# Row maxima of an attention kernel: two full-array products replaced by a pair of 64-row products

## The chip, the cores and the metric

The program runs on all 8 cores of one Trainium2 chip. Each core computes one image of a batch of eight, with its own copy of the weights; the cores exchange nothing. The metric is the device time in microseconds of the slowest core. A core has TensorE (matmuls from SBUF into PSUM), VectorE, ScalarE and GpSimd (element-wise work), and SyncE, which issues most DMAs here. The engines run side by side and wait for each other through semaphores.

## The reference, cut to what matters

```python
# x: (8, 512, 32, 32); 8 heads share one key and one value projection of width 64
def _L0_conv_ref(x, query_proj, key_proj, value_proj, out_proj):
    rx = x.reshape(B, C, -1).transpose(0, 2, 1)
    q = jnp.einsum('bnd,hkd->bnhk', rx, query_proj)
    k = jnp.einsum('bmd,dk->bmk', rx, key_proj)
    attn = jax.nn.softmax(jnp.einsum('bnhk,bmk->bnhm', q, k), axis=-1)
    v = jnp.einsum('bmd,dv->bmv', rx, value_proj)
    o = jnp.einsum('bnhm,bmv->bnhv', attn, v)
    return jnp.einsum('bnhv,dhv->bnd', o, out_proj).reshape(s)

x = x + _L0_conv_ref(_gn(x), ...)   # attention over 1024 pixels, 8 heads
x = x + _L1_conv_ref(_gn(x), ...)   # 3x3 convolution, factored through rank 128
```

All is fp32. The softmax needs, for every query (a pixel of a head), a number near the maximum of its 1024 scores, so that the exponentials stay in range; any number near it does, as it cancels in the quotient.

## The kernel before

**Numbers in two parts.** TensorE multiplies fp32r values (rounded fp32). Where full precision is wanted an operand is kept as a rounded high part and a low part, and a product is the sum of three matmuls: high x high, low x high, high x low (`three_pass`, L277 to L279).

**Tiling.** A core's 8192 queries are cut into 16 sub-units s of 512 (`SUBS`), those of the last two being halves of two heads. Each sub-unit takes 4 steps k (`STEPS`), and g = 4 s + k counts the steps. In a step two key tiles of 128 are done:

- `scores(g, 0)` and `scores(g, 1)`: two matmuls each (L773, L780), into a double PSUM bank `st`. The first multiplies `ka` (rows 0 to 63 the high keys, rows 64 to 127 the low keys) by `qa` (the high queries in both row halves). The second multiplies `kb` (the high keys, and below them a row of ones) by `qb` (the low queries, and in row 64 the negated row maximum): 65 rows of the array.
- ScalarE takes the exponential twice, once to `pf` (full, L635) and once to `ph` (rounded, L638). `ph` has two buffers and waits for the outputs of two steps ago. VectorE (`low`, L1031) and GpSimd (L506) each subtract one half to get the low part `pl`.
- `outputs(g - 2, i)` for i = 0, 1: three matmuls each (L795, L796, L799) of `ph` and `pl` with the values, into `ob`. They run two steps behind the scores (`LAG`).

**The maxima.** The exponentials of sub-unit s need its maxima first. `max_scores(s, n)` (L762) makes one of eight tiles: 128 queries (every fourth column of `qa`, as stationary operand; every second in the last two sub-units) against 512 keys of `ka`, 128 rows deep, so that high and low keys both enter. VectorE's `reduce_max` (L1106) takes the maximum along the keys, `join_max` (L1113) the one of both key halves, and SyncE copies it by DMA into the row of `qb`. The tiles n = 2t and 2t + 1 are the two key halves of one query tile t.

**The ring.** A PSUM tile `ring` of two banks is used in turn by the maxima and by the query projections (12 matmuls, `QUERIES_AT`, after the last outputs of steps (3,3), (5,3), (7,3), (9,3), (11,3)), later also by other products. `ring_items` is their written order; an item waits until the item two places ahead of it was read (`ring_bank_free`). After a projection, ScalarE makes the high queries, VectorE the low ones (`queries_low`), and SyncE spreads them by DMA into `qa` and `qb`.

**The order.** Everything is written out by hand. `ahead_tiles(s, k)` says which maxima are made in a step: tiles of sub-unit s + 1 in k = 0, 1, 2 (two, three and one), and the first two of s + 2 in k = 3. The PE loop puts them singly between the scores and the halves of the outputs; VectorE's loop reduces one ahead of `low` (where `ahead_early` says so) and the others behind it. Sub-unit 0's maxima and the first two of sub-unit 1 are made in the head of the program, between projections, where also the values are transposed by eight products of 64 rows (L878). Near the end small products spread reciprocals (L889, full array, and L896, 64 columns).

## Time and profile before

| | |
|---|---|
| median of 3 runs | 293.95 us (293.47 to 294.77) |
| the profiled execution | 292.7 us, of which 290.9 are the span of its slowest core |
| spans of the 8 cores | 288.2 to 290.9 us |
| PE matmuls | 280.0 us busy, x1225 |
| DVE (VectorE) | 212.8 us busy |
| ACT (ScalarE) | 170.3 us busy |
| POOL (GpSimd) | 155.4 us busy |
| maxima, L762 | 120 matmuls into the ring, 8 into other banks |
| reductions, L1106 | 120 of 683 ns on the ring |

The profile is of one execution, on its slowest core. PE is the row of matmuls and PEld that of weight loads, which overlap matmuls. Matmuls are pipelined: a record lasts about 0.39 us, but the next one starts 0.23 us after it; so the distance of two starts is what a matmul costs. "Idle before" with an arrow names what ended an engine's wait; "issue" is idle time for which the profile shows no wait.

### The profile page before, as it was taken

The numbers are of one execution on the slowest core, as the hardware profiler recorded it, in microseconds if no ns is written. First come the engines' busy times: TensorE is split into PE (matmuls) and PEld (weight loads), VectorE is DVE, ScalarE is ACT, GpSimd is POOL, SyncE is SP. The second block draws the span as 40 slices with busy tenths as digits, with TensorE's granted clock in tenths as the row PEclk, the third lists the DMA queues.
The fourth block names the chain that finished last, engine by engine and source line by source line (L and its number), as shares of the span: only waits on it lengthen the run. The fifth ranks groups of instructions, "written<-read, shape, count | busy, mean of one in ns | idle before, by whom it ended". The sixth has DMA issues, their size and how long they took to land.

```text
span 290.9 us, 3698 instructions; the slowest of 8 cores (288.2 to 290.9 us)
## 1 busy us (share of the span) xinstructions
PE 280.0 (96%) x1225; PEld 228.9 (79%) x1225; DVE 212.8 (73%) x345; ACT 170.3 (59%) x208; POOL 155.4 (53%) x136
## 2 busy tenths in 40 slices
PE   7799999999999999999999999999999999989994
PEld 5577877878888888888888878888888888767893
DVE  1887899898768868985995887578766959575053
ACT  1484576676857767776775767555544884124001
POOL 5394357776625575772866566284343798041001
PEclk9759999999999999999999999999999999999999
DMA  6990130022004005002310400220000000000034
GB/s 166 305 296 0 32 80 0 3 67 62 19 25 104 18 1 127 3 19 54 74 21 2 126 1 21 70 59 21 0 1 18 1 20 0 0 0 3 0 146 145
DMA packets 14371, 15.35 MB, mean 53 GB/s; under 512 B 7952, under 2 KB 8976, under 8 KB 14224
## 3 DMA queue, kind: packets, MB, share of 16 engines
q1 hardware_dynamic: 14080, 14.85, 19.3%
q8 instruction: 10, 0.16, 0.3%
q10 hardware_dynamic: 272, 0.26, 0.3%
q14 instruction: 9, 0.07, 0.1%
HBM read 7.41 MB, written 2.13 MB: 33 GB/s over the span
## 4 chain that ended last, share of the span: by engine, by line
PE 87%; DVE 7%; DMA 3%; issue 1%; ACT 1%; SPq 0%; DVEq 0%
PE ring L762 10%; PE st L773 10%; PE st L780 10%; PE ob L799 9%; PE ob L795 9%; PE ob L796 9%; PE ring L277 4%; PE ring L278 4%; PE ring L279 4%; DMA x<-x 2%; DVE pl L1031 2%; PE st L831 2%; DVE nmax L1106 1%; PE st L277 1%; PE st L1016 1%; PE st L278 1%
## 5 line engine op out<-in xcount | busy, mean ns | idle before, releaser
L506 POOL TENSOR_TENSOR pl<-pf,ph 128x512 fp32r<-128x512 f32 x64 | 84.9, 1330 | 71.4 <-ACT ph L638 69.3
L1106 DVE TENSOR_REDUCE nmax<-ring 128x1 f32<-128x512 f32 x120 | 80.0, 683 | 19.0 <-PE ring L762 17.6
L638 ACT ACTIVATE ph<-st 128x1024 fp32r<-128x1024 f32 x64 | 65.6, 1025 | 35.9 <-PE ob L799 35.9
L635 ACT ACTIVATE pf<-st 128x1024 f32<-128x1024 f32 x64 | 65.8, 1028 | 19.5 <-PE st L780 13.1
L1031 DVE TENSOR_TENSOR pl<-pf,ph 128x512 fp32r<-128x512 f32 x64 | 69.6, 1089 | 0.7 <-ACT ph L638 0.3
L773 PE MATMUL st<-qa,ka 128*128 128x512 f32 x128 | 51.0, 398 | 0.0
L780 PE MATMUL st<-qb,kb 65*128 65x512 f32 x128 | 50.9, 397 | 0.0
L799 PE MATMUL ob<-pl,v 128*128 128x512 f32 x128 | 50.4, 394 | 0.4 <-DVE pl L1031 0.4
L795 PE MATMUL ob<-ph,v 128*128 128x512 f32 x128 | 50.6, 395 | 0.0
L796 PE MATMUL ob<-ph,v 128*128 128x512 f32 x128 | 50.2, 392 | 0.0
L762 PE MATMUL ring<-ka,qa 128*128 128x512 f32 x120 | 48.8, 410 | 1.2 <-DVE nmax L1106 1.2
L762 PEld LDWEIGHTS ring<-ka,qa 128*128 128x128 f32 x120 | 35.1, 294 | 8.4 <-DVE nmax L1106 3.6
L799 PEld LDWEIGHTS ob<-pl,v 128*128 128x128 f32 x128 | 24.0, 188 | 6.6 <-DVE pl L1031 0.9
L796 PEld LDWEIGHTS ob<-ph,v 128*128 128x128 f32 x128 | 24.1, 188 | 5.5
L780 PEld LDWEIGHTS st<-qb,kb 65*128 65x128 f32 x128 | 24.2, 189 | 5.2
L773 PEld LDWEIGHTS st<-qa,ka 128*128 128x128 f32 x128 | 24.3, 190 | 3.8
L795 PEld LDWEIGHTS ob<-ph,v 128*128 128x128 f32 x128 | 24.3, 190 | 2.7 <-issue 0.2
L471 POOL TENSOR_TENSOR onorm<-osum,rbc 64x512 f32<-64x512 f32 x14 | 21.2, 1514 | 8.7 <-DVE otl L1218 6.6
L555 ACT ACTIVATE xh<-x,n_gm 128x512 fp32r<-128x512 f32 x16 | 10.6, 712 | 12.0 <-DVE n_gm L1047 12.0
L1035 DVE BATCH_NORM_STATS2 n_stats<-x 128x6 f32<-128x512 f32 x16 | 10.7, 687 | 7.3 <-DMA x<-x 7.2
L545 POOL TENSOR_TENSOR x<-pf,x 128x256 f32<-128x256 f32 x2 | 1.4, 738 | 20.5 <-ACT pf L677 20.5
L831 PE MATMUL st<-v 128*128 128x512 f32 x24 | 10.6, 596 | 1.8 <-POOL v L409 1.8
(198 smaller groups left out, 384.1 us busy)
## 6 DMA issues: line engine op xcount, KB each, us to landing
qa<-qs SPq DMA_DIRECT2D x28, 128.0 KB, 2.9
x<-x SPq DMA_DIRECT2D x4, 512.0 KB, 7.1
qb<-qs SPq DMA_DIRECT2D x14, 128.0 KB, 2.5
rbc<-bounce SPq DMA_DIRECT2D x14, 128.0 KB, 3.4
out<-x SPq DMA_DIRECT2D x7, 256.0 KB, 2.2
wo_raw<-out_w SPq DMA_DIRECT2D x1, 1024.0 KB, 15.8
pf<-query_w SPq DMA_DIRECT2D x1, 768.0 KB, 12.5
core_raw<-core_w SPq DMA_DIRECT2D x1, 576.0 KB, 13.7
```

The lines of the kernel that those rows point to most:

```text
L471: pool.tensor_tensor(onorm[rows, :], osum[0:64, t % 2, :], rbc[0:64, t % 2, :], ALU.mult).then_inc(o_norm, 1)
L506: pool.tensor_tensor(pl[:, g % 2, cols], pf[:, g % 2, cols], ph[:, g % 2, cols].bitcast(F32), ALU.subtract).then_inc(low_pool, 1)
L635: act.activation(pf[:, g % 2, :], scores, ACT.Exp).then_inc(exp_full, 1)
L638: act.activation(ph[:, g % 2, :], scores, ACT.Exp).then_inc(exp_hi, 1)
L762: pe.matmul(ring_bank(item), max_queries(s, t), ka[:, half(j)], start=True, stop=True).then_inc(ring_made, 1)
L773: pe.matmul(bank, ka[:, m * P:(m + 1) * P], sub_queries(qa, slice(0, P), s), start=True, stop=False)
L780: mm = pe.matmul(bank, kb[0:65, m * P:(m + 1) * P], sub_queries(qb, slice(0, KD + 1), s), start=False, stop=True)
L795: pe.matmul(bank, v1[:, m, :], ph[:, g % 2, cols], start=(m == 0), stop=False)
L796: pe.matmul(bank, v2[:, m, :], ph[:, g % 2, cols], start=False, stop=False)
L799: mm = pe.matmul(bank, v1[:, m, :], pl[:, g % 2, cols], start=False, stop=(m == MT - 1))
L1031: return dve.tensor_tensor(dst, full, high.bitcast(F32), ALU.subtract).then_inc(s, 1)
L1106: dve.tensor_reduce(nmax2[:, t, j:j + 1], ring_bank(item), AX.X, ALU.max, negate=True).then_inc(max_read, 1)
```

## The change

The maxima of sub-units 1 to 15 are made in pairs. `max_pair(s, n)` issues two matmuls one behind the other: rows 0 to 63 of `qa` against the high keys in rows 0 to 63 of `ka`, keys 0 to 511, into one ring bank; and rows 64 to 127 of `qa` (the same queries again) against the high keys in rows 64 to 127 of `kb`, keys 512 to 1023, into the other. Each uses 64 rows of the array, and the low keys don't enter. So `kb` now holds the high keys in rows 64 to 127, ones in row 0 and zeros between; `qb` holds the low queries in rows 64 to 127, the negated maximum in row 0 and zeros between, and the second score matmul takes 128 rows. Both ring banks must be free before a pair. `ahead_pairs` gives one pair per step (two in the first), always right behind the scores; VectorE reduces one half ahead of `low` and the other behind. The first pair of sub-unit s + 2 is made in k = 2 and no longer in k = 3. Sub-unit 0 keeps its full products.

```diff
-        def ahead_tiles(s, k):
-            if s == 0 and k < 2:
-                return [(1, n) for n in ((2, 3, 4), (5, 6))[k]]
-            if k == 3:
-                return [(s + 2, n) for n in (0, 1) if s + 2 < SUBS]
-            return [(s + 1, n) for n in ((2, 3), (4, 5, 6), (7,))[k] if s + 1 < SUBS]
+        def ahead_pairs(s, k):
+            pairs = {0: [(1, 4)], 1: [(1, 6)], 2: [(2, 0)], 3: [(2, 2)]}[k]
+            if (s, k) == (0, 0):
+                pairs = [(1, 2), (1, 4)]
+            return [(s + d, n) for d, n in pairs if s + d < SUBS]
...
-                row = sub_queries(qb, slice(KD, KD + 1), s).bitcast(F32)
+                row = sub_queries(qb, slice(0, 1), s).bitcast(F32)
...
-            pool.memset(kb[:].bitcast(F32), 1.0).then_inc(consts_ready, 1)
-            pool.wait_ge(consts_ready, 8)
+            pool.memset(kb[0:KD].bitcast(F32), 0.0).then_inc(consts_ready, 1)
+            pool.memset(qb[0:KD].rearrange("p a b n -> p (a b n)").bitcast(F32), 0.0).then_inc(consts_ready, 1)
+            pool.wait_ge(consts_ready, 9)
+            pool.memset(kb[0:1].bitcast(F32), 1.0).then_inc(consts_ready, 1)
+            pool.wait_ge(consts_ready, 10)
...
+            def max_pair(s, n):
+                t = n // HALVES
+                for j in range(HALVES):
+                    ring_bank_free(("max", s, n + j))
+                if n == 0 and s == 1:
+                    pe.wait_ge(q0_hi, 3)
+                    pe.wait_ge(kb_done, HALVES)
+                if n == 0 and s >= 2:
+                    for a in range(2) if s == BROKEN else (s % 2,):
+                        pe.wait_ge(q_spread[a], s // 2 * 32)
+                for j, keys in enumerate((ka, kb)):
+                    rows = slice(j * KD, (j + 1) * KD)
+                    pe.matmul(ring_bank(("max", s, n + j)), max_queries(s, t, rows), keys[rows, half(j)],
+                              start=True, stop=True).then_inc(ring_made, 1)
...
-                mm = pe.matmul(bank, kb[0:65, m * P:(m + 1) * P], sub_queries(qb, slice(0, KD + 1), s),
+                mm = pe.matmul(bank, kb[:, m * P:(m + 1) * P], sub_queries(qb, slice(0, P), s),
...
-                if ahead and ahead_early(s, k):
-                    max_scores(*ahead.pop(0))
+                for item in ahead:
+                    max_pair(*item)
```

TensorE, one step with k = 0 in the loop. `st` are the scores, `ob` the outputs, `ring` the maxima. Before:

```order
L773 MATMUL st<-qa,ka 128x512 [waits exp_hi]
L780 MATMUL st<-qb,kb 128x512 [waits max_row,ql_spread]
L773 MATMUL st<-qa,ka 128x512
L780 MATMUL st<-qb,kb 128x512
L762 MATMUL ring<-ka,qa 128x512 [waits max_read]
L795 MATMUL ob<-ph,v1 128x512 [waits exp_hi]
L796 MATMUL ob<-ph,v2 128x512
L799 MATMUL ob<-pl,v1 128x512 [waits low_dve]
L795 MATMUL ob<-ph,v1 128x512
L796 MATMUL ob<-ph,v2 128x512
L799 MATMUL ob<-pl,v1 128x512 [waits low_pool]
L762 MATMUL ring<-ka,qa 128x512 [waits max_read]
```

And now, the same step (line numbers are those of the changed kernel: L780 and L787 the scores, L769 the pair, L802 to L806 the outputs):

```order
L780 MATMUL st<-qa,ka 128x512 [waits exp_hi]
L787 MATMUL st<-qb,kb 128x512 [waits max_row,ql_spread]
L780 MATMUL st<-qa,ka 128x512
L787 MATMUL st<-qb,kb 128x512
L769 MATMUL ring<-ka,qa 128x512 [waits max_read]
L769 MATMUL ring<-kb,qa 128x512
L802 MATMUL ob<-ph,v1 128x512 [waits exp_hi]
L803 MATMUL ob<-ph,v2 128x512
L806 MATMUL ob<-pl,v1 128x512 [waits low_dve]
L802 MATMUL ob<-ph,v1 128x512
L803 MATMUL ob<-ph,v2 128x512
L806 MATMUL ob<-pl,v1 128x512 [waits low_pool]
```

The two maxima, which stood apart with their own waits, now stand together behind one wait.

TensorE at the start of the loop, from the second scores of step (0,0) on. Before, single maxima, three in a row once:

```order
L780 MATMUL st<-qb,kb 128x512
L762 MATMUL ring<-ka,qa 128x512 [waits max_read] x3
L773 MATMUL st<-qa,ka 128x512 [waits exp_hi]
L780 MATMUL st<-qb,kb 128x512
L773 MATMUL st<-qa,ka 128x512
L780 MATMUL st<-qb,kb 128x512
L762 MATMUL ring<-ka,qa 128x512 [waits max_read]
L795 MATMUL ob<-ph,v1 128x512 [waits exp_hi,v_lo]
```

And now:

```order
L787 MATMUL st<-qb,kb 128x512
L769 MATMUL ring<-ka,qa 128x512 [waits max_read]
L769 MATMUL ring<-kb,qa 128x512
L769 MATMUL ring<-ka,qa 128x512 [waits max_read]
L769 MATMUL ring<-kb,qa 128x512
L780 MATMUL st<-qa,ka 128x512 [waits exp_hi]
L787 MATMUL st<-qb,kb 128x512
L780 MATMUL st<-qa,ka 128x512
L787 MATMUL st<-qb,kb 128x512
L769 MATMUL ring<-ka,qa 128x512 [waits q0_spread,max_read]
L769 MATMUL ring<-kb,qa 128x512
```

Two pairs follow each other with nothing between, and a third, of sub-unit 2, stands after the scores of step (0,2).

VectorE, from the reciprocals of a step k = 3 to the low part of the step k = 2 behind it. `pl` is the low part, `nmax2` a reduction, `nmax` the join. Before:

```order
L1208 RECIPROCAL rect<-sumt 128x4 [waits rec_stored,sums_turned]
L1106 TENSOR_REDUCE nmax2<-ring 128x1 [waits max_done,ring_made]
L1106 TENSOR_REDUCE nmax2<-ring 128x1 [waits ring_made] x2
L1031 TENSOR_TENSOR pl<-pf,ph 128x512 [waits av_made,exp_hi,exp_full]
L1106 TENSOR_REDUCE nmax2<-ring 128x1 [waits ring_made] x2
L1031 TENSOR_TENSOR pl<-pf,ph 128x512 [waits av_made,exp_hi,exp_full]
L1106 TENSOR_REDUCE nmax2<-ring 128x1 [waits ring_made] x3
L1113 TENSOR_REDUCE nmax<-nmax2 128x4 [waits max_row,max_read]
L1031 TENSOR_TENSOR pl<-pf,ph 128x512 [waits av_made,exp_hi,exp_full]
```

And now:

```order
L1211 RECIPROCAL rect<-sumt 128x4 [waits rec_stored,sums_turned]
L1111 TENSOR_REDUCE nmax2<-ring 128x1 [waits ring_made] x2
L1036 TENSOR_TENSOR pl<-pf,ph 128x512 [waits av_made,exp_hi,exp_full]
L1111 TENSOR_REDUCE nmax2<-ring 128x1 [waits ring_made] x2
L1036 TENSOR_TENSOR pl<-pf,ph 128x512 [waits av_made,exp_hi,exp_full]
L1111 TENSOR_REDUCE nmax2<-ring 128x1 [waits ring_made]
L1118 TENSOR_REDUCE nmax<-nmax2 128x4 [waits max_row,max_read]
L1111 TENSOR_REDUCE nmax2<-ring 128x1 [waits max_done,ring_made]
L1036 TENSOR_TENSOR pl<-pf,ph 128x512 [waits av_made,exp_hi,exp_full]
```

Of two reductions in a row the first is now the second half of one pair and the other the first half of the next, so every low part lies between the two halves of a pair.

## Rows read from the trace of the kernel before

**Rows 1.** The page, busy time by engine: us, share of the span, count.
```profile
PE 280.0 (96%) x1225; PEld 228.9 (79%) x1225; DVE 212.8 (73%) x345; ACT 170.3 (59%) x208; POOL 155.4 (53%) x136
```
**Rows 2.** Sums by window: stretch, its length, busy per engine, clock, DMA.
```profile
36.00:236.00 200.00, 198.39 (x852) 164.31 (x851) 157.91 (x244) 137.23 (x153) 119.54 (x93) 1.00 0.16 37
```
**Rows 3.** Timeline, PE, one step: start us, length us, engine, line, what.
```profile
69.45 0.40 PE L773 MATMUL st<-qa,ka 128*128 128x512 f32 x1
...
72.24 0.40 PE L773 MATMUL st<-qa,ka 128*128 128x512 f32 x1
```
**Rows 4.** Waits view: who waited for whom; us, times, longest.
```profile
PEld ring L762 <- DVE nmax L1106: 3.6, 8, 0.9
...
PEld ob L799 <- DVE pl L1031: 0.9, 1, 0.9
```
**Rows 5.** Source view of L762's weight loads: ns min/median/max; all, then from 205 us.
```profile
L762 PEld LDWEIGHTS ring<-ka,qa x120: 192/308/311, 35.1 to 225.2; 128*128 128x128 f32 x120
...
L762 PEld LDWEIGHTS ring<-ka,qa x12: 193/194/196, 205.0 to 225.2; 128*128 128x128 f32 x12
```
**Rows 6.** Timeline, PEld and PE, a maximum that waited for its bank.
```profile
53.06 0.31 PEld L762 LDWEIGHTS ring<-ka,qa 128*128 128x128 f32 x1 [0.32 <-DVE nmax L1106]
...
53.53 0.39 PE L795 MATMUL ob<-ph,v 128*128 128x512 f32 x1
```
**Rows 7.** Timeline, PE and PEld, into the 64-row transposes L878 and out.
```profile
32.16 0.40 PE L762 MATMUL st<-ka,qa 128*128 128x512 f32 x1
32.49 0.57 PEld L878 LDWEIGHTS ob<-ident,osum 64*128 64x128 f32 x8 [0.25 <-issue]
32.98 0.22 PE L878 MATMUL ob<-ident,osum 64*128 64x64 f32 x1
33.13 0.19 PEld L277 LDWEIGHTS ob<-xh,wqh 128*128 128x128 f32 x1
33.24 0.19 PEld L278 LDWEIGHTS ob<-xh,wql 128*128 128x128 f32 x1
33.47 0.40 PE L278 MATMUL ob<-xh,wql 128*128 128x512 f32 x1
```
**Rows 8.** Timeline, PE and PEld, into L889 (full array) and L896 (64 columns).
```profile
239.53 0.39 PE L799 MATMUL ob<-pl,v 128*128 128x512 f32 x1
239.54 0.53 PEld L889 LDWEIGHTS ob<-ident,osum 128*128 128x128 f32 x3
...
242.76 0.39 PE L799 MATMUL ob<-pl,v 128*128 128x512 f32 x1
243.08 0.30 PEld L896 LDWEIGHTS ob<-ident,core_raw 128*64 128x64 f32 x3 [0.35 <-issue]
```
**Rows 9.** Timeline, PE and DVE, the end of a query projection.
```profile
83.13 0.39 PE L279 MATMUL ring<-xl,wqh 128*128 128x512 f32 x1
...
84.18 0.69 DVE L1031 TENSOR_TENSOR qs<-ring,qs 128x512 fp32r<-128x512 f32 x1 [2.20 <-ACT qs L550]
```
**Rows 10.** Timeline, POOL and PE, before the first products.
```profile
4.17 0.95 POOL L426 MEMSET kb<- 128x1024 f32 x1
...
9.40 0.35 PE L686 MATMUL ob<-n_ms,neg_avg 128*128 128x2 f32 x2 [2.12 <-DVE n_ms L1041]
```
**Rows 11.** Timeline of SyncE's issues; then the page's DMA issues, last number us to landing.
```profile
87.40 0.60 SPq L359 DMA_DIRECT2D qa<-qs  x1
...
qa<-qs SPq DMA_DIRECT2D x28, 128.0 KB, 2.9
```
**Rows 12.** Timeline, PE and DVE, maximum to low part; source view of the low parts.
```profile
50.00 0.40 PE L762 MATMUL ring<-ka,qa 128*128 128x512 f32 x1
50.43 0.69 DVE L1106 TENSOR_REDUCE nmax<-ring 128x1 f32<-128x512 f32 x1 [0.48 <-PE ring L762]
51.04 1.37 DVE L1031 TENSOR_TENSOR pl<-pf,ph 128x512 fp32r<-128x512 f32 x1
...
L1031 DVE TENSOR_TENSOR pl<-pf,ph x64: 678/993/1777, 40.2 to 245.3; 128x512 fp32r<-128x512 f32 x64
```

More of the change, by code:

```diff
@@ L212, in build_program @@
         out_stored = sem("out_stored")
-        def ahead_tiles(s, k):
-            if s == 0 and k < 2:
-                return [(1, n) for n in ((2, 3, 4), (5, 6))[k]]
-            if k == 3:
-                return [(s + 2, n) for n in (0, 1) if s + 2 < SUBS]
-            return [(s + 1, n) for n in ((2, 3), (4, 5, 6), (7,))[k] if s + 1 < SUBS]
-        def ahead_early(s, k):
-            return not (k == 3 and s % 2 == 0)
+        def ahead_pairs(s, k):
[3 more added lines that the diff above has]
+            return [(s + d, n) for d, n in pairs if s + d < SUBS]
         FIRST_MAXIMA = 2 * QT
@@ L240, in build_program @@
             for k in range(STEPS):
-                ring_items += [("max",) + item for item in ahead_tiles(s, k)]
+                ring_items += [("max", t, n + j) for t, n in ahead_pairs(s, k) for j in range(HALVES)]
                 for kind, at in (("queries", QUERIES_AT), ("project", PROJECT_AT), ("partial", PARTIAL_AT),
@@ L302, in sub_queries, with max_queries @@
             return t[rows, (s // 2) % 2, :, (s % 2) * BLK:(s % 2 + 1) * BLK]
-        def max_queries(s, t):
+        def max_queries(s, t, rows=slice(0, P)):
             if s < BROKEN:
-                return qa[:, (s // 2) % 2, s % 2, t::QT]
-            return qa[:, (s // 2) % 2, t // 2, (s % 2) * BLK + t % 2:(s % 2 + 1) * BLK:2]
+                return qa[rows, (s // 2) % 2, s % 2, t::QT]
+            return qa[rows, (s // 2) % 2, t // 2, (s % 2) * BLK + t % 2:(s % 2 + 1) * BLK:2]
         def half(j):
@@ L603, in _ @@
             for j in range(HALVES):
-                hi(kb[0:KD, half(j)], kv_bank[j][0:KD, :], kb_done)
+                hi(kb[KD:P, half(j)], kv_bank[j][0:KD, :], kb_done)
             for rows in (slice(0, KD), slice(KD, P)):
@@ L871, in _ @@
                         pe.wait_ge(k_lo_pool, 1)
-                    max_scores(s, n)
+                    if s == 0:
+                        max_scores(s, n)
+                    elif n == 0:
+                        max_pair(s, n)
                 else:
@@ L901, in _ @@
                 s, k = g // STEPS, g % STEPS
-                ahead = ahead_tiles(s, k)
+                ahead = ahead_pairs(s, k)
                 if g < G and g != 1:
@@ L907, in _ @@
                 if g == 0:
-                    for _ in range(2):
-                        max_scores(*ahead.pop(0))
+                    max_pair(*ahead.pop(0))
                     for i in range(2):
                         scores(1, i)
-                if ahead and ahead_early(s, k):
-                    max_scores(*ahead.pop(0))
+                for item in ahead:
+                    max_pair(*item)
                 if g == LAG:
                     pe.wait_ge(v_lo, 1)
-                for i in range(2):
-                    if g >= LAG:
+                if g >= LAG:
+                    for i in range(2):
                         outputs(g - LAG, i)
-                    if ahead and (i == 1 or k != 0):
-                        max_scores(*ahead.pop(0))
-                while ahead:
-                    max_scores(*ahead.pop(0))
                 if (s, k) in QUERIES_AT:
@@ L1092, in first_queries_low @@
                 dve.wait_ge(q0_hi, 2 * a + 1)
-                lo(tokens(qb[0:KD, 0, a, :]), pixels(ring_bank(("queries", 0))[rows]), tokens(qa[rows, 0, a, :]), q0_lo)
+                lo(tokens(qb[KD:P, 0, a, :]), pixels(ring_bank(("queries", 0))[rows]), tokens(qa[rows, 0, a, :]), q0_lo)
             def z_low(p):
@@ L1195, in _ @@
                     g = s * STEPS + k
-                    ahead = ahead_tiles(s, k)
-                    if ahead and ahead_early(s, k):
+                    ahead = [(t, n + j) for t, n in ahead_pairs(s, k) for j in range(HALVES)]
+                    if ahead:
                         reduce_max(*ahead.pop(0))
-                    if s + 1 < SUBS and k == 2:
-                        join_max(s + 1)
                     if 1 <= g <= G:
@@ L1210, in _ @@
                         reduce_max(*item)
+                    if s + 1 < SUBS and k == 1:
+                        join_max(s + 1)
                     if (s, k) == (0, 1):
```

13 lines of the change are left out of this document (4 added, 9 removed).

## The prediction

> **What bounds the kernel now.** I read the page's busy table first: TensorE has work in 96% of the span, VectorE in 73% [rows 1]. A busy TensorE can still be a waiting one, so the second view is the sums over 36 to 236 us, the attention loop: 198.4 of 200 us busy at a granted clock of 1.00 [rows 2]. The third is the timeline of one step. From 69.45 to 72.24 us the engine starts twelve matmuls, one per 0.233 us, with no gap [rows 3]. So in the loop the time is the number of matmuls times 0.233, whatever a matmul computes: a round of two sub-units is 8 x 12 + 12 (queries) = 108 matmuls, 25.2 us. VectorE, ScalarE and GpSimd have slack and enter only through a wait. The waits view puts 3.6 us on weight loads of the maxima (L762) that waited for VectorE's reductions [rows 4].
>
> The reader should see two more things. The weights of a maximum are read with a stride of four elements, and such a load lasts 308 ns, against 194 in the last sub-units where the stride is two [rows 5]. It costs nothing as long as it runs under the matmul before it. Where it could not, because L762 had to wait, the next matmul starts 0.47 us after the load and not 0.23 [rows 6]: the bare strided load costs 0.23 us.
>
> **What the change does to TensorE.** 120 full-array maxima become 60 pairs of 64-row products. If the two halves of the array work side by side, a pair takes one pitch and 60 x 0.233 = 14 us go. That holds only if the way into the 64-row shape and out of it is free. Every pair stands between full-array matmuls, so there are 60 ways in and 60 out.
>
> The trace has this very switch once, at the transposes of the values (L878, 64 rows). The matmul before them starts at 32.16 and the first 64-row weight load only at 32.49, marked "issue": it waited for nothing the profile shows [rows 7]. So the way in costs 0.33 us from the last full matmul's start to the next load's start. On the way out the last transpose starts at 32.98, the first full load at 33.13 and its successor at 33.24; the next matmul after it stands at 33.47. With about 0.06 us for the short transpose itself (eight loads in 0.57) the emptying takes 0.09, and the bare load of unit stride 0.11 before its matmul. That this is the shape and not the plain fp32 type or the wait is shown by a control: the fp32 products of L889 use the full array and wait for a semaphore too, and their load starts at 239.54, under the matmul of 239.53; L896 is fp32 as well but 64 columns wide, and its load starts 0.32 after the matmul ahead, again "issue" [rows 8]. Both changes of shape cost the same.
>
> The Trainium skill speaks against the change in the same way: "TensorEngine Tiling (Array Packing)", section Tiling Modes, Key Properties, says that changing the tiling mode, not merely the tile, drains the engine; the trace agrees with its 0.32 to 0.33 us.
>
> The time from the matmul X ahead of a pair to the matmul Y behind it is then:
> - 0.32 from X's start until the array is empty [rows 7, 8];
> - L, the bare strided load of the first half; nothing hides it now. Not shown for 64 rows. Upper bound 0.23, the 128-row load [rows 6]; lower bound 0.12, half of it, as 64-row loads of unit stride follow each other every 0.06 against 0.11 for the full one [rows 7];
> - d, by which the second half starts later. Nothing in the trace has two row halves at work. Bounds 0 (load and product side by side) and 0.23 (one behind the other, a pitch);
> - 0.32, the second product and its emptying, taken as the first term;
> - 0.11, the bare load of Y [rows 7].
>
> That is 0.75 + L + d: at least 0.87, at most 1.21. Two of the four corners, (0.23, 0) and (0.12, 0.12), give 0.98 to 0.99, and I take 0.98. Before, X to Y is three pitches, 0.70. So a pair costs 0.28 us net: the 0.233 saved is in it. The eight pairs of sub-units 14 and 15 have stride two, with L about 0.11, and cost 0.16. **52 x 0.28 + 8 x 0.16 = 15.9 us.**
>
> **The other edits.** (a) A pair needs both ring banks free. After a query projection one bank is freed by the low queries, which end on VectorE at 84.18 + 0.69 = 84.87, for a last query matmul started at 83.13 [rows 9]. Before, the first maximum used the other bank and the second came six outputs later. Now the pair comes after four score matmuls; its load could start at 83.13 + 0.23 + 3 x 0.233 + 0.32 = 84.38 and starts at about 84.93. That is 0.55, at five projections in the loop: **+2.8 us**. (b) In sub-unit 0 the pairs (1,4) and (1,6) have no other matmul between them. By the loop below, less its low part, the second load starts 2.0 us after the first; 0.5 of that is the first pair's own load and product, which its 0.98 holds. The rest, **+1.5 us**, is new. (c) Most waits of before go, since TensorE comes later to each: by estimate 2.1 of the 3.6 on reductions and 0.8 of the 0.9 on a low part [rows 4], **-2.9 us**. (d) The score matmul of the low queries takes 128 rows instead of 65: same pitch, nothing. (e) GpSimd clears two areas more. The 128 x 1024 fill of kb starts at 4.17 and takes 0.95; now follow 2048 and 1024 elements, so the constants are ready near 8.0, and the product that waits for them starts at 9.40 because of VectorE's sums [rows 10]. Nothing: the 1.4 us between hide it, and only what goes beyond them would count. (f) Pair (1,0) also waits for ScalarE's rounded copy of the keys, which the scores right behind it waited for before: one product earlier, nothing. (g) The pair with n = 0 of sub-unit s + 2 moves one step forward, ahead of the place where the queries come by DMA. SyncE issues the fourth copy at 87.40 and such a copy lands in 2.9 us, at 90.3 [rows 11]; the pair would come at 83.36 + 2 x 3.08 + 1.2 = 90.7. Only sub-unit 14 needs all four. Nothing, with 0.4 us to spare; a late landing would cost its lateness once. Row 0 for the maxima and rows 64 to 127 for the low queries are the same number of DMAs.
>
> **Sum:** 15.9 + 2.8 + 1.5 - 2.9 = +17.3 us. On the profiled execution's own 292.7 that is 310.0; the median of the runs shown is 1.25 above that execution, so **311.2 us**, 5.9% slower.
>
> **Does VectorE keep up?** A pair frees its banks only after reduction, low part, reduction. Counted from the pair's load: 0.23 load, 0.43 to the first reduction (50.00 to 50.43), 0.61 to the low part (51.04), the low part, 0.69 and about 0.06. The low part lasts 0.68 to 1.78, median 0.99 [rows 12], less 0.08 of overlap with its successor; I take 1.0. The loop is 2.6 at the shortest, 3.0 with 1.0, 3.8 at the longest. TensorE's own way from pair to pair is 0.98 + 9 x 0.233 = 3.08. So VectorE stays just behind TensorE, by 0.06 in the middle case.
>
> **Rivals.**
> 1. *No drain, and a short loop: faster.* The 64-row loads run ahead under full matmuls, and the step is 2.56 on TensorE. Then VectorE's loop decides. With a short low part it is 2.62; a round is seven such steps and one with queries (6.2: load, product, six outputs and twelve query matmuls, then 1.8 to the low queries' end), 24.5 against 25.2, times the 7.25 rounds of the 58 steps with a pair = -5, and -2 for waits: 287 us. The point from which it decides is a loop of 2.7; above that even this case is slower, about 300 with a low part of 1.0. For it: such loads do run ahead among full shapes [rows 8]. Against it: all switches of shape in the trace wait. The Trainium skill has a rule for this side also: "TensorE: Matmul & The Clock Gate", Part 3, The mechanism, lets a load for other row groups go ahead of matmuls in flight and has packed products start some 4 ns apart. By it d would be 0 and, were the shapes changed without a drain, the time the one just given; no row here shows such a case.
> 2. *The halves don't work side by side* (the change doesn't do what it says): d = 0.23 and L = 0.23, 52 x 0.51 + 8 x 0.39 = 29.6 instead of 15.9: 325 us.
> 3. *VectorE becomes the bound.* If the low part meets GpSimd's part in most steps, it takes 1.7 instead of 1.0 and the step 3.7. In a third of 50 steps that is 17 x 0.6 = +10: 321 us. For it: the margin is 0.06. Against it: with a longer step GpSimd's 1.3 us lie more and more ahead of the low part.
>
> **How the numbers follow.** Drain with side-by-side halves (L and d at their bounds, 303 to 318): 0.62. Drain with serial halves: 0.17. VectorE the bound on top of the drain: 0.09. No drain: 0.12, of which faster 0.07, within 0.5% 0.02, slower 0.03. The lower bound of the drain is 0.87: 52 x 0.17 + 8 x 0.1 + 1.4 = 11.0, 305, less 2 if the first pairs cost less: 303. The upper end takes in rival 2 with a little of rival 3: 327. Outside lie the no-drain cases and the far end of rival 3, near 2 in 10. Half a percent, 1.5 us, is about what a measurement of this kernel can tell from no change. Faster 0.08, same 0.03, slower 0.89.
>
> **What would show it.** The load of a pair's first half starts 0.32 us after the matmul ahead, marked "issue", in nearly all 60 pairs; X to Y is 0.9 to 1.2; steps of 3.1 instead of 2.8; idle on the weight-load row of 15 us or more, the matmul row less. The second half's start after the first gives d, a lone 64-row strided load gives L. At each of the five projections the pair waits for the low queries. Wrong I would be if the pair's loads start under the matmul ahead; then the time turns on VectorE's loop. A granted clock below 1.00 in the loop would be a cost that no term here holds.

## The result, and the profile after

| | before | after |
|---|---|---|
| median | 293.71 us (293.45 to 294.77) | 317.62 us (316.73 to 319.29) |
| ratio, 95% interval | | 1.0795 (1.0756 to 1.0834) |
| span of the slowest core | 290.9 us | 315.6 us |

The changed kernel is 8% slower, 23.9 us, where 17.3 was forecast. The page of the changed kernel, the lines that answer to [rows 1], then its clock line and its costliest groups:

```profile
span 315.6 us, 3747 instructions; the slowest of 8 cores (313.0 to 315.6 us)
PE 295.5 (94%) x1225; PEld 216.2 (68%) x1225; DVE 207.4 (66%) x345; ACT 169.1 (54%) x208; POOL 156.1 (49%) x138
...
PEclk9669987999999999999999999999999999999999
...
L1111 DVE TENSOR_REDUCE nmax<-ring 128x1 f32<-128x512 f32 x120 | 81.7, 683 | 49.6 <-PE ring L769 49.4
...
L769 PE MATMUL ring<-ka,qa 64*128 64x512 f32 x60 | 35.9, 598 | 9.1 <-DVE nmax L1111 5.4
...
L769 PEld LDWEIGHTS ring<-ka,qa 64*128 64x128 f32 x60 | 17.4, 290 | 31.5 <-DVE nmax L1111 20.4
...
L802 PEld LDWEIGHTS ob<-ph,v 128*128 128x128 f32 x128 | 24.2, 189 | 17.4 <-issue 13.4
```

TensorE has as many matmuls as before (1225) and less to do in them, and still its row grew from 280.0 to 295.5 us. The weight-load row shows where: 31.5 us of idle time just before the loads of the pairs, and 13.4 before the load of the first output behind them. VectorE did not become the bound: its reductions waited 49.4 us for the pairs.

One pair in the loop, timeline of PE, then of PEld. Columns: start, length, engine, line, what; in brackets the idle time before and what ended it:

```profile
68.96 0.39 PE L787 MATMUL st<-qb,kb 128*128 128x512 f32 x1
69.28 0.62 PE L769 MATMUL ring<-ka,qa 64*128 64x512 f32 x1
69.28 0.62 PE L769 MATMUL ring<-kb,qa 64*128 64x512 f32 x1
69.82 0.50 PE L802 MATMUL ob<-ph,v 128*128 128x512 f32 x1
70.16 0.39 PE L803 MATMUL ob<-ph,v 128*128 128x512 f32 x1
```

```profile
69.27 0.30 PEld L769 LDWEIGHTS ring<-ka,qa 64*128 64x128 f32 x1 [0.35 <-DVE nmax L1111]
69.28 0.30 PEld L769 LDWEIGHTS ring<-kb,qa 64*128 64x128 f32 x1
69.82 0.19 PEld L802 LDWEIGHTS ob<-ph,v 128*128 128x128 f32 x1 [0.24 <-issue]
69.93 0.19 PEld L803 LDWEIGHTS ob<-ph,v 128*128 128x128 f32 x1
```

Read it from the last score matmul (68.96). The first load of the pair stands 0.31 behind it, as in [rows 7, 8]. The loads of the two halves start within 0.01 us of each other and so do the products, so d = 0. From the pair's load to Y's load (69.27 to 69.82) it is 0.55: the bare strided load 0.23 and the second emptying 0.32. Where a load is bare, the matmul's record begins with the load and not behind it (69.82 twice), so Y's true start is read from its successor: L803 at 70.16, less a pitch, is 69.93. X to Y is thus 0.97 where three pitches were 0.70. Over the 52 pairs with stride four the mean is 0.971, over the last eight 0.86.

The waits view: who waited for whom, us, times, longest:

```profile
PEld ring L769 <- DVE nmax L1111: 20.4, 39, 1.7
PEld ring L769 <- issue: 10.7, 20, 1.0
...
PE ring L769 <- DVE qs L1036: 3.0, 5, 0.6
```

The 20.4 us "for nmax" are a trap. In 25 of these 39 pairs the load starts 0.32 to 0.33 us behind the matmul ahead, as it does where the row says "issue": the banks came free just ahead of the moment at which the array was empty, so the name is VectorE's and the 0.32 us are the shape's. What is truly waited for is what goes beyond 0.32: summed over all 60 pairs 10.4 us on this core (9.4 to 11.6 over the eight).

Where they lie: 3.8 at five of the first six pairs, 3.2 at the five query projections, 0.5 at one DMA, the other 2.9 in the steady part. The waits at the start did a second damage. Sums by window (stretch, length, busy per engine PE, PEld, DVE, ACT, POOL, then granted clock, DMA share and GB/s), two pieces of the start:

```profile
36.00:46.00 10.00, 6.80 (x25) 3.71 (x23) 6.72 (x11) 5.50 (x6) 5.25 (x5) 0.93 0.33 79
46.00:51.00 5.00, 5.00 (x14) 3.42 (x12) 1.89 (x3) 1.38 (x2) 0.91 (x1) 0.50 0.02 0
```

and PE's timeline there:

```profile
40.32 0.59 PE L769 MATMUL ring<-ka,qa 64*128 64x512 f32 x1 [0.32 <-DVE nmax L1111]
...
42.39 0.59 PE L769 MATMUL ring<-ka,qa 64*128 64x512 f32 x1 [1.44 <-DVE nmax L1111]
...
45.23 0.78 PE L769 MATMUL ring<-ka,qa 64*128 64x512 f32 x1 [1.10 <-DVE nmax L1111]
...
46.56 0.63 PE L803 MATMUL ob<-ph,v 128*128 128x512 f32 x1
46.99 0.63 PE L806 MATMUL ob<-pl,v 128*128 128x512 f32 x1
```

The pairs wait 1.44 and 1.10 us. Within the second of these waits, at 44.60, the granted clock falls to 0.50 (TensorE's 1.2 GHz) for some 7 us, and the pitch is 0.43 (46.56 to 46.99) instead of 0.233. All eight cores show a fall (clock 0.72 over 40 to 52 us on seven, 0.86 on one); it begins between 40.8 and 44.6, on some of them already in the first of the two waits. The second score matmul of the loop and the fourth of step (1,0), before and then now:

```profile
35.99 0.40 PE L780 MATMUL st<-qb,kb 65*128 65x512 f32 x1
...
46.86 0.40 PE L780 MATMUL st<-qb,kb 65*128 65x512 f32 x1
```

```profile
37.05 0.39 PE L787 MATMUL st<-qb,kb 128*128 128x512 f32 x1
...
53.52 0.39 PE L787 MATMUL st<-qb,kb 128*128 128x512 f32 x1
```

The later of them is 6.7 us late: 5.6 arise between the two (10.87 became 16.47), 0.3 are the first pair, which stands ahead of them, and 0.8 come from ahead of that pair, whose cause is not shown. (The first score matmul starts anywhere between 34.2 and 36.7 on the eight cores of this one execution, so 0.8 may be scatter.) After that point the kernel loses 18.0 us more.

### The profile page after: what moved, and what is told of

Read it like the earlier page. It is cut to its first block, busy times and chain, and to the rows that moved or that the text cites. A ratio compares the mean times of both kernels' runs of the same rounds, so it can differ in the third digit from the quotient of the medians.

```text
span 315.6 us, 3747 instructions; the slowest of 8 cores (313.0 to 315.6 us)
## 1 busy us (share of the span) xinstructions
PE 295.5 (94%) x1225; PEld 216.2 (68%) x1225; DVE 207.4 (66%) x345; ACT 169.1 (54%) x208; POOL 156.1 (49%) x138
## 4 chain that ended last, share of the span: by engine, by line
PE 78%; DVE 12%; DMA 4%; issue 3%; ACT 1%; SPq 0%; DVEq 0%
PE ob L802 11%; PE ring L769 11%; PE ob L806 8%; PE ob L803 8%; PE st L780 7%; PE st L787 7%; DVE pl L1036 4%; PE ring L270 4%; PE ring L272 4%; PE ring L271 4%; DVE nmax L1111 3%; DMA x<-x 2%; PE st L838 2%; PE st L270 1%; DMA qa<-qs 1%
## 5 line engine op out<-in xcount | busy, mean ns | idle before, releaser
L1111 DVE TENSOR_REDUCE nmax<-ring 128x1 f32<-128x512 f32 x120 | 81.7, 683 | 49.6 <-PE ring L769 49.4
L631 ACT ACTIVATE pf<-st 128x1024 f32<-128x1024 f32 x64 | 65.6, 1025 | 17.3 <-PE st L787 12.4
L1036 DVE TENSOR_TENSOR pl<-pf,ph 128x512 fp32r<-128x512 f32 x64 | 65.6, 1025 | 0.0
L802 PE MATMUL ob<-ph,v 128*128 128x512 f32 x128 | 57.1, 446 | 0.0
L780 PE MATMUL st<-qa,ka 128*128 128x512 f32 x128 | 51.4, 401 | 0.0
L806 PE MATMUL ob<-pl,v 128*128 128x512 f32 x128 | 50.8, 397 | 0.0
L803 PE MATMUL ob<-ph,v 128*128 128x512 f32 x128 | 50.7, 396 | 0.0
L787 PE MATMUL st<-qb,kb 128*128 128x512 f32 x128 | 50.5, 394 | 0.0
L769 PE MATMUL ring<-ka,qa 64*128 64x512 f32 x60 | 35.9, 598 | 9.1 <-DVE nmax L1111 5.4
L769 PEld LDWEIGHTS ring<-ka,qa 64*128 64x128 f32 x60 | 17.4, 290 | 31.5 <-DVE nmax L1111 20.4
L769 PE MATMUL ring<-kb,qa 64*128 64x512 f32 x60 | 36.5, 609 | 0.0
L802 PEld LDWEIGHTS ob<-ph,v 128*128 128x128 f32 x128 | 24.2, 189 | 17.4 <-issue 13.4
L780 PEld LDWEIGHTS st<-qa,ka 128*128 128x128 f32 x128 | 24.3, 190 | 5.9 <-issue 0.7
L806 PEld LDWEIGHTS ob<-pl,v 128*128 128x128 f32 x128 | 24.3, 190 | 5.8
L787 PEld LDWEIGHTS st<-qb,kb 128*128 128x128 f32 x128 | 24.3, 190 | 5.1
L803 PEld LDWEIGHTS ob<-ph,v 128*128 128x128 f32 x128 | 24.4, 191 | 3.1
L467 POOL TENSOR_TENSOR onorm<-osum,rbc 64x512 f32<-64x512 f32 x14 | 20.3, 1450 | 11.5 <-DVE otl L1223 10.9
L769 PEld LDWEIGHTS ring<-kb,qa 64*128 64x128 f32 x60 | 17.4, 290 | 0.0
```

The costliest lines, as they stand in the source:

```text
L467: pool.tensor_tensor(onorm[rows, :], osum[0:64, t % 2, :], rbc[0:64, t % 2, :], ALU.mult).then_inc(o_norm, 1)
L631: act.activation(pf[:, g % 2, :], scores, ACT.Exp).then_inc(exp_full, 1)
L769: pe.matmul(ring_bank(("max", s, n + j)), max_queries(s, t, rows), keys[rows, half(j)], start=True, stop=True).then_inc(ring_made, 1)
L780: pe.matmul(bank, ka[:, m * P:(m + 1) * P], sub_queries(qa, slice(0, P), s), start=True, stop=False)
L787: mm = pe.matmul(bank, kb[:, m * P:(m + 1) * P], sub_queries(qb, slice(0, P), s), start=False, stop=True)
L802: pe.matmul(bank, v1[:, m, :], ph[:, g % 2, cols], start=(m == 0), stop=False)
```

## The experiments

All ratios are to the kernel before; 95% intervals in brackets. Diffs are against the changed kernel where nothing else is said.

### Is it the shape? Three ways to vary it

**The second product on the rows of the first.**

```diff
-    rows = slice(j * KD, (j + 1) * KD)
-    pe.matmul(..., max_queries(s, t, rows), keys[rows, half(j)], ...)
+    rows = slice(0, KD)
+    pe.matmul(..., max_queries(s, t, rows), ka[rows, half(j)], ...)
```

> The changed kernel, but both products of a pair use rows 0 to 63 (high keys in ka for both halves), so that they can't stand side by side. Theory (the halves of a pair run at the same time and this is worth a pitch): the second product starts 0.23 us later, matmul ahead to matmul behind is 1.20 instead of 0.97, 60 x 0.23 = 14 us more, 331 us. Rival (side by side or not, the array takes the two columns streams one after the other and the records only look simultaneous): the same time, 317 to 319 us.

326.21 us, 1.1084 (1.1036 to 1.1132), 8.6 above the changed kernel and 5 short of the 331 expected. PE's timeline of it:

```profile
76.86 0.40 PE L787 MATMUL st<-qb,kb 128*128 128x512 f32 x1
77.19 0.85 PE L769 MATMUL ring<-ka,qa 64*128 64x512 f32 x2
77.97 0.50 PE L802 MATMUL ob<-ph,v 128*128 128x512 f32 x1
78.31 0.39 PE L803 MATMUL ob<-ph,v 128*128 128x512 f32 x1
```

From 76.86 to 78.31 it is 1.45, less a pitch 1.22, against 0.97: the second half now costs its own pitch. So the halves do work side by side in the changed kernel. The 60 x 0.23 = 14 us show only as 8.6, because the waits beyond 0.32 ahead of the pairs sank from 10.4 to 5.4 us on the profiled cores (9.4 to 11.6 over all cores there, 5.4 to 8.0 here): TensorE comes later, and what it waited for is nearer or done. A cost added to TensorE is partly paid out of such waits.

**Half of the maxima as lone 64-row products in the kernel before.** Every odd tile uses rows 0 to 63 of `ka`; places and waits are those of before.

```diff
     # max_scores of the kernel before
+    rows = slice(0, KD) if s >= 1 and n % 2 == 1 else slice(0, P)
-    pe.matmul(..., max_queries(s, t), ka[:, half(j)], ...)
+    pe.matmul(..., max_queries(s, t, rows), ka[rows, half(j)], ...)
```

> The kernel before with its own order and waits; every second maximum (odd n, sub-units 1 to 15) is made by one product of 64 rows (high keys alone), the others stay full. Nothing is paired. Theory: each of the 60 changes of shape costs 0.32 to empty + 0.23 bare load + 0.32 stream and empty + 0.11 bare load = 0.98 between neighbours that stood 0.47 apart, so 0.51, and 0.40 for the eight with stride two: 29.7 us more, less some 2 for waits that are covered: 321 us (319 to 324). Rival (pairing and joint waits are the cost, a change of shape in a steady stream is free): 293 to 296 us.

319.22 us, 1.084 (1.0786 to 1.0894): +25.5 us, at the lower end of what was expected. PE's timeline, then PEld's:

```profile
78.61 0.39 PE L800 MATMUL ob<-pl,v 128*128 128x512 f32 x1
78.93 0.62 PE L763 MATMUL ring<-ka,qa 64*128 64x512 f32 x1
79.47 0.50 PE L796 MATMUL ob<-ph,v 128*128 128x512 f32 x1
79.81 0.39 PE L797 MATMUL ob<-ph,v 128*128 128x512 f32 x1
```

```profile
78.93 0.30 PEld L763 LDWEIGHTS ring<-ka,qa 64*128 64x128 f32 x1 [0.36 <-issue]
```

The same block, 1.20 less a pitch = 0.97, for one product instead of two. Nothing else was changed, no bank is awaited jointly, and the clock didn't fall in the loop on any core. 60 blocks at 0.97 instead of two pitches (0.47) are 30 us less the strided ones near the end and some waits. This is the clearest proof: the cost belongs to the change of shape, and a pair merely gets its second product free.

**Unit-stride loads in the pairs.**

```diff
-    return qa[rows, (s // 2) % 2, s % 2, t::QT]
+    return qa[rows, (s // 2) % 2, s % 2, t * P:(t + 1) * P]
```

> The changed kernel, but in sub-units 0 to 13 a tile's 128 queries are read as neighbours and not as every fourth column, so the maxima reach the wrong queries; the amount of work is the same. Theory (the bare load of a pair costs by its stride: 0.66 us from a pair's load to the next matmul with stride four, 0.54 in the eight pairs with stride two): 52 x 0.11 = 5.7 us less, 312 us. Rival (the load's length does not matter as the waits on reductions take up what it gives): 316 to 318 us.

315.24 us, 1.0683 (1.0612 to 1.0753), where 312 was expected: a miss. Source view, weight loads of L769 (ns min/median/max), first the changed kernel's, then this one's:

```profile
L769 PEld LDWEIGHTS ring<-ka,qa x60: 189/305/307, 36.2 to 247.1; 64*128 64x128 f32 x60
```

```profile
L769 PEld LDWEIGHTS ring<-ka,qa x60: 182/183/285, 34.7 to 245.0; 64*128 64x128 f32 x60
```

Each load is 0.12 shorter, and from the pair's load to Y it is 0.547 instead of 0.655. That gives L = 0.23 for stride four and 0.12 for stride one, and 52 x 0.11 = 5.7 us. Only 2.4 came: the time beyond 0.32 ahead of the pairs rose from 10.4 to 13.0, and in a wait of 2.7 us for the queries' DMA the clock of the profiled core fell again, at 71.6, as it did on two other cores. So the length of a load is shown by its rows, and what it is worth in the whole kernel only roughly.

### Is it the joint wait?

**Full-array products in the same places.** No change of shape is left; low keys enter again.

```diff
-    pe.matmul(..., max_queries(s, t, rows), keys[rows, half(j)], ...)
+    pe.matmul(..., max_queries(s, t), ka[:, half(j)], ...)
```

> The changed kernel with its order, waits and one bank rule for both banks, but each of a pair's two products uses all 128 rows, as before (queries twice against high and low keys). Theory (the shape change costs): 0.27 us go at each of 52 pairs and 0.16 at each of 8, 15.3 us together, while VectorE's loop, which was just covered, now shows and gives back some 2: about 304 us, between 302 and 306; the loads of a pair's first product start under the matmul ahead wherever no reduction is waited for. Rival (the cost is the pairing itself, its joint wait for two banks): no change worth the name, 312 or more. The waits for the low queries, five of 0.64, stay in both.

311.67 us, 1.0595 (1.0549 to 1.064). I had expected 304, so this one was a miss, and the most telling run. Taking the shape away gives back 6.0 us only; the pairs alone, with full products, still cost 18 (among them a DMA wait of 2.5 us, shown next, and a clock that fell near 40 us on four of the eight cores). PE's timeline of it:

```profile
70.03 1.08 PE L769 MATMUL ring<-ka,qa 128*128 128x512 f32 x2 [2.52 <-DMA qa<-qs]
...
157.17 0.39 PE L787 MATMUL st<-qb,kb 128*128 128x512 f32 x1
158.12 0.83 PE L769 MATMUL ring<-ka,qa 128*128 128x512 f32 x2 [0.56 <-DVE nmax L1111]
158.78 0.39 PE L802 MATMUL ob<-ph,v 128*128 128x512 f32 x1
```

From 157.17 to 158.12 it is 0.95 where a pitch is 0.233. 34 of the 59 pairs of the loop wait so for both banks, by 0.1 to 0.8 us in the steady part: a step without the drain takes TensorE 2.8, and reduction, low part, reduction take longer. Beyond the pitch all waits ahead of pairs sum to 16.8 us on this core, the DMA's included. The load of the pair's first product stands behind the wait, so it is bare: from 158.12 to 158.78 it is 0.66 for two products, 0.2 more than two pitches, and over all pairs these loads are 7.9 us. So the drain and the joint wait lie largely on top of each other: the blocks are worth 15.3 us by their rows, the full-product pairs lose 18, and both together lose 23.9. Taking away one exposes the other.

**Reductions over 256 of the 512 keys.** The maxima are then those of half the keys.

```diff
-    dve.tensor_reduce(nmax2[:, t, j:j + 1], ring_bank(item), AX.X, ALU.max, ...)
+    dve.tensor_reduce(nmax2[:, t, j:j + 1], ring_bank(item)[:, 0:BLK], AX.X, ALU.max, ...)
```

> The changed kernel, but VectorE reduces only 256 of each product's 512 keys, so a reduction takes some 0.35 instead of 0.69 us; the maxima used are those of half the keys. The pair's loop through VectorE is 0.7 us shorter. Theory (10.4 us of the pair loads' delay beyond 0.32 are waits, 3.8 at the start, 3.2 for the low queries and 3.3 on reductions in the steady part): the last go except the DMA wait, of the first 1.5 go: 314 us, and 311.5 if the clock then doesn't fall. Rival (the emptying and the bare loads alone set the pace, VectorE is never in the way): 317 us.

313.08 us, 1.0645 (1.0594 to 1.0696): 4.5 less. The reductions are 32 us shorter in all (49.7 us busy, 81.7 in the changed kernel), and this buys what the waits in the steady part and a piece of the start are worth, and no more. The clock still fell at the start on five of the eight cores. The drain stays.

### The start, the projections, the DMA

**Small filler products in the first steps,** so that TensorE is at work while it waits; nothing reads their result before the outputs write the bank anew.

```diff
+    # ahead of the first pair: both parts of v's semaphores, then one product into ob[:, 0]
+    warm_up(1, ob[:, 0, :])
...
+    if g <= 2:
+        warm_up((1, 5, 4)[g], ob[:, 0, :])
     for item in ahead:
         max_pair(*item)
```

> The changed kernel with 11 full-array filler products in the waits of the first steps (1 ahead of pair (1,2), 1 ahead of (1,4), 5 ahead of (1,6), 4 ahead of (2,0)), results unused. They fit into idle time that is there. Theory (these waits, 3.8 us between 37 and 46 us, are what lets the granted clock fall to its half for 3.4 to 6.8 us at 41 to 51 us): the clock stays at 1.00 through the loop and 2.5 to 3 us go, 315 us. Rival (the clock falls because of the shape changes, or by chance): the same fall, 317.5 to 318.5 us.

314.16 us, 1.0675 (1.0631 to 1.0719). Windows of it, same columns:

```profile
36.00:46.00 10.00, 9.53 (x37) 6.18 (x36) 7.56 (x13) 5.24 (x6) 4.73 (x4) 1.00 0.19 43
46.00:51.00 5.00, 5.00 (x21) 3.34 (x20) 2.97 (x5) 3.56 (x4) 2.41 (x2) 1.00 0.00 0
```

Eleven products *more*, and 3.5 us less time: in these windows the clock is 1.00, and on none of the eight cores does it fall in the loop. The waits themselves are still there under the fillers, and the wait for the queries' DMA at pair (4,0) grew from 0.5 to 1.5. What the fall of the clock was worth is best read at the start alone: from the second score matmul of the loop to the fourth of step (1,0) it is 13.95 us here, against 16.47 in the changed kernel. That is 2.5 us (1.4 to 2.5 over the cores). The medians differ by 3.5; the rest of it is not explained.

**The pair behind a projection placed after the outputs** (on VectorE `low` then stands ahead of both reductions).

```diff
+    late = k == 0 and (s - 1, 3) in QUERIES_AT
+    if not late:
         for item in ahead:
             max_pair(*item)
     # ... outputs(g - 2, 0), outputs(g - 2, 1)
+    if late:
+        for item in ahead:
+            max_pair(*item)
```

> The changed kernel, but in the five steps behind a query projection the pair is issued after the six output matmuls and not before them, and VectorE makes the low part before both reductions. Theory (the five waits of 0.64 us for the low queries are real losses): they go, 3.2 us, and each leaves a wait of about 0.35 at the next pair, since only four matmuls stand between: 1.5 us less, 316 us. Rival (what is waited for there is waited for elsewhere anyway): 317 to 318 us.

314.80 us, 1.0731 (1.0688 to 1.0774): 2.8 less. The five waits for the low queries (0.64 each, 3.2) are gone, 0.39 (five times) and 0.56 (four times) appeared at pairs further on, and the DMA wait grew to 1.5.

**All three remedies together:** the fillers, the late pair, and the spreading of sub-units 4 and 5's queries issued earlier in SyncE's order.

```diff
     # SyncE's loop
-    spread_queries_high(2)         # at the head of s == 2, behind the sums of s == 1
+    if s == 1:
+        sp.wait_ge(st_made, 2 * STEPS)
+        spread_queries_high(2)     # ahead of sp.wait_ge(rec_done, s)
```

> The changed kernel with three edits together: the 11 fillers in the first steps, the late pair behind projections, and the DMA copies of the queries of sub-units 4 and 5 issued before the sums' return and not behind it. All waits found so far are addressed, the shape changes stay. Theory: fillers 3.5 and late pairs 1.5 less; the DMA wait of pair (4,0), which grew to 1.5 us with the fillers, goes: 311 us. What then is left over the kernel before, about 17 us, is nearly the 15.4 us of 60 shape changes. Rival (some other cost holds): 314 us or more.

311.73 us, 1.0618 (1.0576 to 1.066), as expected. And the same with full-array products:

> The kernel of e8_freed_pairs (fillers, late pair behind projections, early copies), with both products of a pair over all 128 rows as in e1_full_pairs. Against e8_freed_pairs only the shape differs, with the waits of the start, the projections and the copies out of the way in both. Theory (60 shape changes cost 15.4 us, part of it hidden under waits for both banks): steps of 2.9 us through VectorE's loop instead of 3.05, and a bare second load of 0.2 at each waiting pair: 302 us, 299 to 304. Rival (asking for both banks at once costs as much as the shape): 308 us or more, as in e1_full_pairs.

305.57 us, 1.0407 (1.0348 to 1.0465), a little above the range. Without start, projections and DMA in the way, the shape is worth 6.2 us to this arrangement, about the 6.0 between the changed kernel and its full-product form. And pairs of full products still cost 12.6 us over the kernel before, which took 293.0 beside them: that part of the 18 is neither the start, nor the projections, nor the copies.

### A version that beats both

**Full single maxima, two in every step.** From the kernel before; two steps of each sub-unit had two, one had three, one had one.

```diff
     # against the kernel before
     def ahead_tiles(s, k):
         if s == 0 and k < 2:
             return [(1, n) for n in ((2, 3, 4), (5, 6))[k]]
-        if k == 3:
-            return [(s + 2, n) for n in (0, 1) if s + 2 < SUBS]
-        return [(s + 1, n) for n in ((2, 3), (4, 5, 6), (7,))[k] if s + 1 < SUBS]
+        items = {0: [(1, 3), (1, 4)], 1: [(1, 5), (1, 6)], 2: [(1, 7), (2, 0)], 3: [(2, 1), (2, 2)]}[k]
+        return [(s + d, n) for d, n in items if s + d < SUBS]
     def ahead_early(s, k):
-        return not (k == 3 and s % 2 == 0)
+        return True
...
-    if ahead and (i == 1 or k != 0):   # the second stands between outputs(0) and outputs(1)
+    if ahead:
```

and the early spreading of the queries, as above.

> The kernel before with full products of 128 rows, its order evened out: two single maxima in every step from (0,2) on, one behind the scores and one between the two halves of the outputs, each with its own bank and wait, the first of sub-unit s + 2 in k = 2, and the early DMA copies of the queries of sub-units 4 and 5. Theory (the waits of the pair kernel come from asking for both banks at once, and those of the kernel before from steps with three maxima): no wait on reductions in the steady part, 1 to 2 us less than before, 292.5 us. Rival (moving sub-unit s + 2's first maximum forward is what costs, through the DMA copies and VectorE): 296 us or more.

291.32 us, 0.9932 (0.9909 to 0.9955): 0.7% or 2.0 us faster than the kernel before, which took 293.37 beside it. That is small, but clear of the noise. Its page, its loop as in [rows 2], and what is left of the first line of [rows 4] (the second is gone):

```profile
span 289.4 us, 3699 instructions; the slowest of 8 cores (286.7 to 289.4 us)
```

```profile
36.00:236.00 200.00, 199.35 (x861) 165.86 (x860) 161.62 (x245) 138.00 (x156) 123.41 (x95) 1.00 0.17 37
```

```profile
PEld ring L763 <- DVE nmax L1107: 2.1, 6, 0.9
```

TensorE is now busy 199.35 of 200 us; there were 198.39. It also prices the pair as such. It lies 20.4 us below the pairs with all remedies (311.73), which is about 15.3 for the blocks, 5.0 for the waits beyond 0.32 that stayed and 2.6 for the eleven fillers, less the 3 us of waits that this loop still has. And it lies 14 us below the full-product pairs with all remedies (305.57). Its VectorE order is that of the pairs, one reduction ahead of `low` and one behind, and the first maximum of sub-unit s + 2 is made just as early; so the joint wait is the likely cause of these 14 us, and not the moved reductions. No run changes the wait alone.

**The same without the earlier spreading.**

> The evened-out kernel of full single products, with the DMA copies of the queries of sub-units 4 and 5 issued where they were before. Tells the order of the maxima from the early copies. Theory (the even order is what gains; the first maximum of sub-unit 4 is asked for near 70.2 us and copies issued near 63 land in 3 to 6 us): the same as the version with early copies, 291.3 us, within 0.3%. Rival (the early copies carry it; without them the maximum waits as pair (4,0) did, 1.5 to 2.5 us): 293 us.

295.10 us, 1.0025 (0.9999 to 1.0051). I had expected 291.3 and put the moment at which tile (4,0) asks for its queries at 70.2; it is 64.3. SyncE's issue and PE's timeline:

```profile
61.88 0.57 SPq L358 DMA_DIRECT2D qa<-qs  x1
...
64.13 0.39 PE L798 MATMUL ob<-pl,v 128*128 128x512 f32 x1
66.14 0.63 PE L761 MATMUL ring<-ka,qa 128*128 128x512 f32 x1 [1.63 <-DMA qa<-qs]
66.57 0.63 PE L794 MATMUL ob<-ph,v 128*128 128x512 f32 x1
```

In the faster version the same issue stands at 56.14 and the maximum starts at 64.66 with no wait:

```profile
56.14 0.98 SPq L358 DMA_DIRECT2D qa<-qs  x1
```

The wait costs 1.8 us, and behind it the pitch is 0.43 again (66.14 to 66.57), on five of the eight cores. By the ratios the missing early copies cost 2.7 us. The even spread brings its gain only together with the early copies. The early copies alone were not tried; in the kernel before no maximum waits for a copy in the waits view, so nothing there asks for them.

## Why the prediction was right in sign and size, and what it missed

Its own terms against the trace of the changed kernel, in us of the span:

| term | forecast | measured |
|---|---|---|
| 60 changes of shape | 15.9 | 15.3 (52 x 0.27 + 8 x 0.16) |
| (a) low queries at five projections | +2.8 | +3.2 |
| (b) the start | +1.5 | +5.1 |
| (c) waits in the rest of the loop | -2.9 | +1.0 |
| sum | 17.3 | 24.6 |

The start is the 6.7 us at step (1,0) without its six pairs at 0.27 (1.6). Line (c) is 3.3 us of waits after it, less the 2.3 of before. The span grew by 24.7.

- **The block.** Emptying 0.32, bare strided load 0.23, d = 0, emptying 0.32, bare load 0.11: 0.98 forecast, 0.97 measured. The choice of L at its upper and d at its lower bound was right, but it was a choice: the corners of the bounds were 0.87, 0.98, 1.10 and 1.21, and (0.12, 0.12), by which the prediction backed its 0.98, is none of them; the lone 64-row products show L apart from d, and the products on the same rows show what d = 0.23 would have been. Rival 2 is out. The Trainium skill, "TensorE: Matmul & The Clock Gate", Part 3, The mechanism, which has products of different row groups start some 4 ns apart, agrees with the products of the two halves here, both at 69.28.
- **(a)** held: 0.64 at each projection instead of 0.55, and the run with the late pair takes it away.
- **(b) is the step that failed.** It counted one wait of 1.5 between (1,4) and (1,6) and took the clock for granted. That wait came as forecast: the second load starts 2.07 us behind the first (forecast 2.0). There were four more (0.39, 0.36, 1.13 and 0.24 beyond the 0.32), but the kernel before has 2.0 us of waits in the same stretch too. What the term lacked was the clock, which halved among these waits: 2.5 us, as the run with fillers shows. With fillers the stretch takes 3.1 us more than before (13.95 against 10.87), of which five pairs at 0.27 are 1.4; so 1.7 is left for the waits, near the forecast 1.5. The other 0.8 of the 5.1 arose ahead of the first pair. The prediction did say that no term held a fall of the clock.
- **(c) had the wrong sign.** Before's waits went, but others took their place. The timeline of DVE shows why. Behind a low part of 1.51 a reduction and, once in two sub-units, a further step (L1223) stand in the way of the next pair:

```profile
159.05 1.51 DVE L1036 TENSOR_TENSOR pl<-pf,ph 128x512 fp32r<-128x512 f32 x1
160.49 0.68 DVE L1111 TENSOR_REDUCE nmax<-ring 128x1 f32<-128x512 f32 x1
161.09 0.68 DVE L1223 TENSOR_TENSOR otl<-onorm,oth 128x512 fp32r<-128x512 f32 x1
```

  The 0.06 us between VectorE's loop (3.0) and TensorE's step (3.08) was a mean. Around it some long low parts go over, by 0.44 and 0.19 in the places that repeat once per query projection. This is rival 3 in small: 3 us, not 10.
- **(g)** looked at sub-unit 14, where 0.4 us were to spare. Sub-unit 4 was the tight one. Its copies stand in SyncE's queue behind the return of the sums, and pair (4,0) waited for them:

```profile
69.14 0.57 SPq L352 DMA_DIRECT2D qa<-qs  x1
...
72.86 0.59 PE L769 MATMUL ring<-ka,qa 64*128 64x512 f32 x1 [0.47 <-DMA qa<-qs]
```

  That is only 0.5 us in the changed kernel, but 1.5 to 2.8 in every version that reached the place sooner, and it ate part of each remedy.
- **Rival 1** (no drain, 287 us) is out. Its loop of VectorE was a fair worry though, and priced too low: with full products the pairs don't drain, and the kernel takes 311.67 us, or 305.57 with the other waits out of the way, where the rival had about 300 at its slowest.
- What the profile was to show: at least 0.32 is there ahead of all 60 pairs, but it is marked "issue" in only 20 and with VectorE's name in 39.

So the sign and most of the size (15.3 of 24.6) came from the mechanism that was forecast. Two smaller terms missed: (b) by a fall of the clock and (c) in its sign.

What stays open: no run gives the full-product pairs a wait for each bank with all else the same, so the share of the joint wait in their 18 us is argued and not shown. What set the start back by 0.8 us ahead of the first pair is open too.

## What to carry to other kernels

Before you put small-row products among full ones, count the changes of shape. Each change here costs twice 0.09 us of emptying beyond a pitch (0.32 against 0.233) and two bare loads (0.23 and 0.11): 0.51 us in all, most of it in the loads, and a pair saves one pitch of 0.233. So by estimate three pairs would have to follow each other, at a pitch each, before the change pays; no run here tries it. Two products that ask for both buffers at once tie TensorE to the reader's whole loop, where singles in turn overlap with it; measure that with full-size products before you blame the shape. When an item moves forward, look up every copy that it waits for and what stands ahead of that copy in its queue, for the earliest use and not just the last; and when two costs overlap, expect that taking one away gives back only a part.

## What was unexpected of the hardware

- The loads of two row halves run together, also when both are strided: 69.27 and 69.28, and Y's load 0.55 behind. A load of 64 rows with stride four is as long bare (0.23) as one of 128 rows [rows 6]; with stride two or one it is 0.12.
- From a full matmul's start to the next load one emptying takes the same 0.32 us for fewer rows (the pairs, the lone products) as for fewer columns [rows 8].
- Among or just behind waits of 1.4 and 1.1 us between work, or one of 1.8 us, the clock fell to half, for 3.4 to 6.8 us in the changed kernel and 3.4 in the run with late copies; with eleven fillers in between it stayed at 1.00. In the last run with full products cores 0 and 1 showed 0.81 from 288 us on.
- The high queries for which pair (4,0) waits are copied right behind the return of the sums in both kernels. The second of the two copies landed 2.7 to 3.9 us after issue before and 2.8 to 6.7 in the changed kernel, over the eight cores; issued ahead of the return of the sums it took 3.4 to 3.6. What makes it so long is not shown.
